# Attention on eight cores: two accumulator banks that change roles with each block of eight steps

## The chip, the cores and the metric

The kernel runs on the 8 cores of one Trainium2 chip. A pair of cores takes one batch element, each core one half of its tokens; no core talks to another. Each core has five engines with an instruction queue of their own: PE (TensorE: matmuls, transposes), DVE (VectorE), ACT (ScalarE), POOL (GpSimd) and SP (here only DMA issues). Engines order themselves with semaphores: `wait_ge` stops the engine that executes it, and everything behind it in that engine's program, until the count is reached. The time is the device time of the slowest core, in microseconds (us).

## The reference, cut to what matters

```python
def kernel_func(q, k):
    scores = jnp.einsum('bhqd,bhkd->bhqk', q, k) / jnp.sqrt(jnp.asarray(HD, q.dtype))
    w = jax.nn.relu(scores)
    return w / (jnp.sum(w, axis=-1, keepdims=True) + KERN_EPS)
...
qkv = (x @ w_qkv).reshape(Bx, Sx, H, 3 * HD)          # x: 4 x 1024 x 128, 16 heads of 8
...
out = jnp.einsum('bhqk,bhkd->bhqd', kernel_func(q, k), v)
out = out @ w_out + b_out
y = x + out                                            # then a layer norm of y
...
x = x + _L0_attn_a_ref(_layernorm(x, axis=-1), ...)
x = x + _L0_ffn_ref(_layernorm(x, axis=-1), ...)       # 8 routed and 2 shared experts
x = x + _L0_attn_b_ref(_layernorm(x, axis=-1), ...)    # a selective state-space layer
x = x + _L0_ffn_ref(_layernorm(x, axis=-1), ...)
```

The weights of attention are a relu of the scores, divided by their sum. The change lies in the first layer only.

## The kernel before, in words

Four stages follow each other on each core: attention (`attention`), the first experts (`ff1`), the state-space layer, the second experts. Attention computes all 1024 queries; the experts take them in two chunks of 512. The work on the first chunk up to its routing is woven into the second half of attention.

**Steps and blocks.** Attention has 64 steps (`STEPS`) in 8 blocks of `TB` = 8. A block is one half of the queries (blocks 0 to 3 the first half, 4 to 7 the second) and one group of 4 heads. Step m of a block takes one tile of 128 keys: `score(m)` makes the scores of the 4 heads by 512 queries in two pairs of heads (pairs 2m and 2m+1), each pair in one of `RING` = 3 score tiles of PSUM; ACT and DVE apply the relu (L275, L343) and write `w`, a ring of 6; `values(m)` multiplies `w` with the values and adds up over the block's 8 steps in the bank `psO` (L431). A row of ones beside the values gives the sum of the weights.

**PE's program** is the loop at L446: for each m first `score(m + 1)`, then the task of step m if it has one, then `values(m)`. Scores of pair u wait for the relu of pair u - 3, values for both relus of their step.

**Who does which relu.** Pair 2m is always ACT's. Pair 2m+1 is DVE's, except in the steps of `ACT_HAS_BOTH` (L110): 11, 23, and the step behind each stage that DVE does for the first chunk (40, 42, 44, 47, 50, 52, 54, 56, 58, 60).

**Tasks** (`misc_tasks`, L115) are the other work of PE in attention. All write the one bank `psM`. A projection (L453) makes q or k of one head group and one half of the tokens: ACT copies it to `raw` one step later, behind that step's relus (L308), and POOL splits it into a high and a low part (`split`, L203), which the scores then read. A turn (L435) transposes the sums of the block before: at the first step of block b+1, ACT copies `psO` to `oT` (`o_out`, L278), PE turns `oT` into `psM`, DVE normalises one step after the turn (L348). The other tasks are stages of the first chunk (`FIRST_CHUNK`, L103): heads turned and projected, the normalised x turned (`turn_xn`), `route`, `turn_parts`. Before each task PE waits on `free`: that the task before has been taken out of `psM`. At the first step of a block, `values` waits until `o_out` has emptied `psO` (L427).

**POOL's program** is one list: the 13 splits in the order of the projections, with a piece of the expert weights split behind each one from the fifth on (there are 8 pieces, L229 to L235), then constants of the state-space layer (L248 to L252), `zero_parts`, then the first chunk's stages `out_root`, `add_normed` (adds the normed attention output into x) and `in_root`, each of which waits for DVE.

**DVE's program** goes through the steps: its relu of step m, the normalising of a turn at step m - 1, then the stages of `FIRST_CHUNK` at step m. `in_stats` (step 46) first waits until `add_normed` has written x (L585).

Of the kernel before, what the change touches and what calls it, by code (L numbers as in the profile page):

```python
# [16 lines left out]
P = 128  # L17
TB = S // P
HALF = S // 2
HALVES = S // HALF  # L20
CT = HALF // P
H, HD = 16, 8
HG = 4
# [36 lines left out]
class Tokens:  # L60
# [27 lines left out]
    def norm(self, dve, t, out, src):  # L88
# [12 lines left out]


FIRST_CHUNK = dict(turn_heads=36, heads_out=37, project_heads=38, out_sum=39, out_stats=41, out_scale=43,  # L103
                   in_stats=46, in_norm=49, turn_xn=50, xn_out=51, xn_low=51, route=52, compare=53, rank=55, take=57, tanh=58,
                   shares=59, turn_parts=60, parts_out=61)
ON_DVE = "out_sum", "out_stats", "out_scale", "in_stats", "in_norm", "xn_low", "compare", "rank", "take", "shares"


# [3 lines left out]
PLACE = [sum(ON_ACT[v] == ON_ACT[u] for v in range(u)) for u in range(PAIRS)]  # L112


def misc_tasks():  # L115


    tasks = {}
    for g in range(1, GROUPS):
        at = (g - 1) * TB  # L120
        tasks[at], tasks[at + 1], tasks[at + 4] = ("project", "k", g, 0), ("project", "q", g, 0), ("project", "k", g, 1)
    for g in range(GROUPS):
        tasks[(GROUPS - 1 + g // 2) * TB + (0, 3)[g % 2]] = ("project", "q", g, 1)
    for b in range(BLOCKS - 1):
        tasks[(b + 1) * TB + (1 if b + 1 == GROUPS else 6)] = ("turn", b)
    for stage, m in FIRST_CHUNK.items():
        if stage in ("turn_heads", "project_heads", "turn_xn", "route", "turn_parts"):
            assert m not in tasks
            tasks[m] = ("first", stage)
    return tasks  # L130


def attention(nc, k, a, ff):

    with ExitStack() as ctx:
# [15 lines left out]
        oT = sb("oT", [P, 2, HALF])  # L151
        den, inv_den = sb("den", [P, CT, HG]), sb("inv_den", [P, CT, HG])
        scores = [pb(f"scores{j}", 2 * HALF) for j in range(RING)]
        psO, psM = pb("psO", HALF), pb("psM", HALF)
        ones_set = sem("ones_set")
        weights_loaded = sem("weights_loaded")
        xn_ready, xn_turned, xnT_ready = sem("xn_ready"), sem("xn_turned"), sem("xnT_ready")
# [4 lines left out]
        o_copied, o_turned, o_steps, o_done = sem("o_copied"), sem("o_turned"), sem("o_steps"), sem("o_done")  # L162
        block = ctx.enter_context(nc.Block())

        ff.psX = ff.psY = psM
        halves = [slice(h * HALF, (h + 1) * HALF) for h in range(HALVES)]
        tiles = [list(range(h * CT, (h + 1) * CT)) for h in range(HALVES)]
        tasks = misc_tasks()
        projects = [t for _, t in sorted(tasks.items()) if t[0] == "project"]

        FIRST = (("k", 0), ("q", 0), ("k", 1))
        first_place = (scores[1][:, 0:HALF], psM[:, :], scores[1][:, HALF:])
        low_of = {"k": 0, "q": 1}
        v_place = (psO[:, :], scores[2][:, 0:HALF])

        def wait_relu(eng, u):
            eng.wait_ge(act_relu if ON_ACT[u] else dve_relu, PLACE[u] + 1)
# [79 lines left out]
        @block.scalar  # L257
        def _(act):
            act.dma_start(k.ident[:, :], a["ident"]).then_inc(k.ident_loaded, 16)
            act.dma_start(k.minus_half[:, :], a["minus_half"]).then_inc(k.half_loaded, 16)  # L260
            for dst, name in ((w_qk["k"][:, :, :], "w_k"), (w_qk["q"][:, :, :], "w_q"), (w_v[:, :], "w_v"), (low_rows[:, :], "low_rows")):
                act.dma_start(dst, a[name]).then_inc(weights_loaded, 16)

            def v_out(h):

                act.wait_ge(ones_set, 1)
                act.wait_ge(v_projected, h + 1)
                out = v_in[:, h * CT:(h + 1) * CT, 0:H * VW].rearrange("p t (h c) -> p t h c", c=VW)[:, :, :, 0:HD]
                act.copy(out, v_place[h].rearrange("p (t h d) -> p t h d", t=CT, d=HD)).then_inc(v_ready, 1)

            def relu(u):
                act.wait_ge(scored, u + 1)
                if u >= W_RING:
                    act.wait_ge(valued, (u - W_RING) // 2 + 1)
                act.activation(w[:, u % W_RING], scores[u % RING][:, :].rearrange("p (h q) -> p h q", h=2), ACT.Relu,  # L275
                               scale=SCALE).then_inc(act_relu, 1)

            def o_out(b):  # L278
                act.wait_ge(valued, (b + 1) * TB)
                if b >= 2:  # L280
                    act.wait_ge(o_turned, b - 1)
                act.copy(oT[:, b % 2], psO[:, :]).then_inc(o_copied, 1)

            for h in range(HALVES):
                act.wait_ge(xn_turned, h + 1)
                act.copy(xnT[:, halves[h]], scores[0][:, halves[h]]).then_inc(xnT_ready, 1)
            for n in range(len(FIRST)):
                act.wait_ge(projected, n + 1)
                if n >= 2:
                    act.wait_ge(first_split, n - 1)  # L290
                act.copy(high[:, n % 2], first_place[n]).then_inc(high_ready, 1)
            v_out(0)
            v_out(1)
            done = 0
            for m in range(STEPS + 1):
                for u in (2 * m, 2 * m + 1):
                    if u < PAIRS and ON_ACT[u]:
                        relu(u)
                if m and m % TB == 0:
                    o_out(m // TB - 1)  # L300
                if m == STEPS // 2:
                    act.wait_ge(k.ssm_weights_loaded, k.ssm_weights_total)
                    act.activation(k.neg_a[:, :, :], k.a_log[:, :, :], ACT.Exp).then_inc(k.exp_a, 1)
                if tasks.get(m - 1, ("",))[0] == "project":
                    act.wait_ge(projected, len(FIRST) + done + 1)
                    if done >= 2:
                        act.wait_ge(later_split, done - 1)
                    act.copy(raw[:, done % 2], psM[:, :]).then_inc(raw_ready, 1)  # L308
                    done += 1
                for stage in ff.act_stages:  # L310
                    if FIRST_CHUNK[stage] == m:
                        ff.act_stages[stage](act, 0)
                if m == STEPS - 3:
                    act.preload_act_table_set("silu_and_others")

        @block.vector
        def _(dve):
# [29 lines left out]

            def normalise(b):  # L348

                t = psM[:, :].rearrange("p (t h c) -> p t h c", t=CT, h=HG)  # L350
                dve.wait_ge(o_turned, b + 1)
                step.did(dve.tensor_scalar(den[:, :, :], t[:, :, :, HD], KERN_EPS, None, ALU.add))
                step.wait(dve)
                step.did(dve.reciprocal(inv_den[:, :, :], den[:, :, :]))
                step.wait(dve)
                half, g = b // GROUPS, b % GROUPS
                out = k.heads[:, half * CT:(half + 1) * CT, g * HG * HD:(g + 1) * HG * HD].rearrange("p t (h d) -> p t h d", d=HD)
                dve.tensor_tensor(out, t[:, :, :, 0:HD], inv_den[:, :, :].unsqueeze(3).broadcast_to([P, CT, HG, HD]),
                                  ALU.mult).then_inc(o_done, 1)

            for m in range(STEPS + 1):
                for u in (2 * m, 2 * m + 1):
                    if u < PAIRS and not ON_ACT[u]:
                        relu(u)
                if tasks.get(m - 1, ("",))[0] == "turn":
                    normalise(tasks[m - 1][1])
                for stage in ff.dve_stages:
                    if FIRST_CHUNK[stage] == m:
                        ff.dve_stages[stage](dve, 0)
            normalise(BLOCKS - 1)  # L370

        @block.tensor
        def _(pe):
# [9 lines left out]
            pe.wait_ge(ones_set, 1)  # L383
            ones = v_in[:, 0:CT, 0:P]
            for _ in range(WARM_START):
                pe.matmul(psO[:, :], ones[:, 0], ones, start=True, stop=True)
            pe.wait_ge(k.ident_loaded, 16)
            for h in range(HALVES):
                pe.wait_ge(xn_ready, (h + 1) * CT)
# [31 lines left out]
            def values(m):  # L421

                g, kt, b = m // TB % GROUPS, m % TB, m // TB
                if kt == 0:
                    pe.wait_ge(v_ready, HALVES)
                    if b:
                        pe.wait_ge(o_copied, b)  # L427
                wait_relu(pe, 2 * m)
                wait_relu(pe, 2 * m + 1)
                for j in range(HG):  # L430
                    mm = pe.matmul(psO[j * STRIP:(j + 1) * STRIP, :], v_in[:, kt, (g * HG + j) * VW:(g * HG + j) * VW + STRIP], w[:, (2 * m + j // 2) % W_RING, j % 2],  # L431
                                   start=(kt == 0), stop=(kt == TB - 1))
                mm.then_inc(valued, 1)

            def turn(b):  # L435
                pe.wait_ge(o_copied, b + 1)
                for t in range(CT):
                    mm = pe.transpose(psM[:, t * P:(t + 1) * P], oT[:, b % 2, t * P:(t + 1) * P], k.ident[:, :])
                mm.then_inc(o_turned, 1)


# [4 lines left out]
            for m in range(STEPS):  # L446
                if m + 1 < STEPS:
                    score(m + 1)
                if m in tasks:
                    pe.wait_ge(*free)  # L450
                    kind, *which = tasks[m]
                    if kind == "project":
                        project(*which, psM[:, :]).then_inc(projected, 1)  # L453
                        made += 1
                        free = raw_ready, made
                    elif kind == "turn":
# [3 lines left out]
                    else:  # L460
                        if which[0] == "turn_heads":
                            pe.wait_ge(o_done, GROUPS)
                        ff.pe_stages[which[0]](pe, 0)
                        free = release[which[0]]
                values(m)
# [1072 lines left out]
```

## Time and profile before

| | |
|---|---|
| median of 3 runs | 434.29 us (433.52 to 434.38) |
| the profiled execution, its own time | 434.92 us |
| its span, first to last instruction, slowest core (core 1) | 433.1 us |
| spans of the 8 cores | 425.7 to 433.1 us |
| busy over the span: PE, DVE, ACT, POOL | 306.4, 310.4, 197.2, 202.2 us |
| attention's steps on core 1 | from about 24 to 150 us |

All rows below are of core 1. Times in rows count from the start of the span. A line such as L431 is a line of the kernel before. In a row of the order of time, the number in brackets is the time for which the engine stood idle just ahead of it, and what released it. The clock column is the granted clock of PE as a share of 2.4 GHz.

### The profile page before, as it was taken

How to read it: one execution, taken by the hardware profiler on the slowest of the kernel's cores; microseconds unless marked ns; L12 is line 12 of the kernel's file. 1: busy time of each engine (PE TensorE's matmuls, PEld its weight loads, DVE VectorE, ACT ScalarE, POOL GpSimd, SP SyncE). 2: the span in 40 equal slices, each digit the busy share in tenths (PEclk: the TensorE clock that was granted, in tenths of full speed). 3: DMA queues.
4: the chain of work that ended last, by engine and by line, in shares of the span. 5: the costliest groups of instructions: out<-in, count | busy, mean ns of one | idle time of the engine just before them, and what ended most of it. 6: DMA issues, size and time to landing. Idle time of an engine off the chain costs nothing. (4 is left out here: it accounts for less than half of the span.)

```text
span 433.1 us, 4466 instructions; the slowest of 8 cores (425.7 to 433.1 us)
## 1 busy us (share of the span) xinstructions
PE 306.4 (71%) x1439; PEld 139.3 (32%) x1439; DVE 310.4 (72%) x386; ACT 197.2 (46%) x299; POOL 202.2 (47%) x141
## 2 busy tenths in 40 slices
PE   4599999999998888998965557000155556668895
PEld 1232232333242265765521213000011112225672
DVE  4157466766666458866248999999999999965752
ACT  1267667666778634444254277413422224000452
POOL 3036666745300027446127665547755555251353
PEclk9599999999999989999998596755598885689997
DMA  5740000000000000000040311223723321000000
GB/s 100 201 120 2 2 1 2 0 2 2 0 2 3 0 2 0 0 2 0 0 104 27 96 43 54 77 73 73 170 98 100 97 102 65 2 0 0 0 2 25
DMA packets 15834, 17.83 MB, mean 41 GB/s; under 512 B 3521, under 2 KB 9218, under 8 KB 15810
## 3 DMA queue, kind: packets, MB, share of 16 engines
q1 hardware_dynamic: 14946, 16.88, 13.9%
q10 hardware_dynamic: 864, 0.66, 0.9%
q8 instruction: 12, 0.20, 0.2%
q14 instruction: 12, 0.10, 0.1%
HBM read 17.14 MB, written 0.39 MB: 40 GB/s over the span
## 5 line engine op out<-in xcount | busy, mean ns | idle before, releaser
L1336 DVE TENSOR_TENSOR_SCAN ssm_state<-ssm_decay,ssm_feed 128x1026 f32<-128x1026 f32 x32 | 107.4, 3386 | 0.0
L343 DVE TENSOR_SCALAR att_w<-att_scores 128x1024 f32<-128x1024 f32 x52 | 63.7, 1225 | 44.4 <-PE att_scores L417 44.0
L275 ACT ACTIVATE att_w<-att_scores 128x1024 f32<-128x1024 f32 x76 | 75.6, 1025 | 31.7 <-PE att_scores L417 31.7
L1394 PE MATMUL ssm_psY<-ssm_part,ident 128*128 128x512 f32 x56 | 40.1, 860 | 68.6 <-POOL ssm_part L1234 68.6
L776 POOL TENSOR_TENSOR ffn_hidden_low<-ffn_hidden,ffn_hidden_high 128x512 fp32r<-128x512 f32 x30 | 38.4, 1288 | 87.8 <-ACT ffn_hidden_high L797 87.8
L431 PE MATMUL att_psO<-att_w,att_v_in 128*32 128x512 f32 x512 | 68.0, 604 | 4.2 <-ACT att_w L275 2.2
L1234 POOL TENSOR_TENSOR ssm_part<-ssm_state,ssm_c_all 128x1024 f32<-128x1024 f32 x14 | 44.3, 3166 | 34.4 <-DVE ssm_state L1336 32.1
L1207 POOL TENSOR_TENSOR ssm_feed<-ssm_dx,ssm_b_all 128x1024 f32<-128x1024 f32 x13 | 43.0, 3327 | 23.5 <-DVE ssm_state L1336 23.5
L1394 PEld LDWEIGHTS ssm_psY<-ssm_part,ident 128*128 128x128 f32 x56 | 13.7, 266 | 94.3 <-POOL ssm_part L1234 82.0
L1288 ACT ACTIVATE ssm_decay<-ssm_delta,neg_a 128x512 f32<-128x512 f32 x64 | 42.3, 712 | 3.1 <-PEq L709 3.1
L417 PE MATMUL att_scores<-att_q,att_k 32*128 32x512 f32 x256 | 37.8, 495 | 1.4 <-ACT att_w L275 1.0
L417 PEld LDWEIGHTS att_scores<-att_q,att_k 32*128 32x128 f32 x256 | 17.0, 181 | 54.5 <-issue 49.3
L832 DVE TENSOR_TENSOR ffn_silu<-ffn_silu,ffn_psC 128x512 f32<-128x512 f32 x24 | 16.5, 686 | 21.3 <-PE ffn_psC L885 19.2
L1207 DVE TENSOR_TENSOR ssm_feed<-ssm_dx,ssm_b_all 128x1024 f32<-128x1024 f32 x19 | 31.7, 1669 | 0.0
L790 ACT ACTIVATE ffn_silu<-ffn_psP 128x512 f32<-128x512 f32 x30 | 18.0, 600 | 25.8 <-PE ffn_psP L657 25.7
L208 POOL TENSOR_SCALAR att_kept_high<-att_raw,att_low_rows 128x512 fp32r<-128x512 f32 x13 | 9.0, 692 | 40.9 <-ACT att_raw L308 40.8
L837 DVE TENSOR_TENSOR ffn_hidden<-ffn_silu,ffn_psG 128x512 f32<-128x512 f32 x30 | 20.5, 686 | 5.7 <-PE ffn_psG L657 4.8
L797 ACT CAST ffn_hidden_high<-ffn_hidden 128x512 fp32r<-128x512 f32 x30 | 18.6, 619 | 11.0 <-DVE ffn_hidden L837 10.0
L1286 ACT COPY ssm_feed<-ssm_carry 128x2 f32<-128x2 f32 x16 | 3.1, 193 | 44.2 <-issue 44.2
L431 PEld LDWEIGHTS att_psO<-att_w,att_v_in 128*32 128x32 f32 x512 | 10.4, 108 | 26.2 <-issue 20.8
L657 PE MATMUL ffn_psP<-ffn_xnT_high,w_high 128*128 128x512 f32 x30 | 15.7, 522 | 4.0 <-DVE ffn_hidden L837 2.7
L1293 ACT COPY ssm_carry<-ssm_state 128x2 f32<-128x2 f32 x16 | 3.1, 192 | 32.0 <-DVE ssm_state L1336 32.0
(230 smaller groups left out, 505.1 us busy)
## 6 DMA issues: line engine op xcount, KB each, us to landing
ssm_b_all<-bc_rows SPq DMA_DIRECT2D x32, 256.0 KB, 3.5
ssm_c_all<-bc_rows SPq DMA_DIRECT2D x14, 256.0 KB, 4.1
w<-in_fc SPq DMA_DIRECT2D x1, 1024.0 KB, 11.3
x<-in_x SPq DMA_DIRECT2D x2, 256.0 KB, 5.6
w<-in_fc SPq DMA_DIRECT2D x1, 512.0 KB, 6.0
conv_w<-in_conv_w SPq DMA_DIRECT2D x1, 512.0 KB
ssm_xs<-bc_rows SPq DMA_DIRECT2D x2, 256.0 KB, 6.8
att_w_k<-in_w_k ACTq DMA_DIRECT2D x1, 256.0 KB, 6.9
```

The source lines that it names most:

```text
L275: act.activation(w[:, u % W_RING], scores[u % RING][:, :].rearrange("p (h q) -> p h q", h=2), ACT.Relu, scale=SCALE).then_inc(act_relu, 1)
L343: dve.tensor_scalar(w[:, u % W_RING], scores[u % RING][:, :].rearrange("p (h q) -> p h q", h=2), SCALE, 0.0, ALU.mult, ALU.max).then_inc(d ...
L417: mm = pe.matmul(scores[u % RING][:, j * HALF:(j + 1) * HALF], qk["k"][r, g, kt * P:(kt + 1) * P], qk["q"][r, g, halves[half]], start=True ...
L431: mm = pe.matmul(psO[j * STRIP:(j + 1) * STRIP, :], v_in[:, kt, (g * HG + j) * VW:(g * HG + j) * VW + STRIP], w[:, (2 * m + j // 2) % W_RI ...
L776: pool.tensor_tensor(hidden_low[:, n % RING_H], hidden[:, n % RING_H], hidden_high[:, n % RING_H].bitcast(F32), ALU.subtract).then_inc(low ...
L797: act.copy(hidden_high[:, n % RING_H], hidden[:, n % RING_H]).then_inc(high_ready, 1)
L837: dve.tensor_tensor(hidden[:, n % RING_H], silu[:, s % 2], psG[s % 2][:, :], ALU.mult).then_inc(hidden_ready, 1)
L1207: eng.tensor_tensor(feed[:, i % SSM_RING, :, 1:], dx[:, :, halves[h]], b, ALU.mult).then_inc(pool_feed if FEED_ON_POOL[i] else dve_feed, 1)
L1234: eng.tensor_tensor(part_place(n), state[:, OWN_AT[n] % SSM_RING, :, 1:], c.unsqueeze(1).broadcast_to([P, MT, HALF]), ALU.mult).then_inc(p ...
L1288: act.activation(decay[:, i % SSM_RING, e, 1:], delta[:, e, halves[h]], ACT.Exp, scale=k.neg_a[:, e, n:n + 1]).then_inc(decay_ready, 1)
L1336: dve.tensor_tensor_scan(flat(state), flat(decay), flat(feed), 0.0, ALU.mult, ALU.add).then_inc(scanned, 1)
L1394: mm = pe.matmul(psY[e][:, :], k.ident[:, :], part_place(n)[:, e], start=False, stop=(n == SUM_ORDER[-1]))
```

## The change

The two accumulator banks become `psO[0]` and `psO[1]`. Block b adds up in `psO[b % 2]`; the other one, `psO[spare(m)]`, takes the projections, the turns and the first chunk's stages during that block. At the start of a block PE no longer waits for the copy of the block just ended, but for the block before that, and for the last task's result to have been taken. Each task waits for the copy of the block just ended, since it writes that block's bank. For this the first task of a block moves away from its first step: projections of k and q for the next group go from offsets 0, 1 and 4 to 1, 2 and 6, turns from 6 to 4 (or 5, or 1, by `TURN_AT`). The projections of q for the second half go from steps 24, 27, 32, 35 to 25, 27, 41, 43. `turn_xn`, `xn_out`, `xn_low`, `route`, `compare` and `rank` come one step later, and by `ACT_HAS_BOTH` the steps with both relus on ACT become 53, 55, 57 in place of 52, 54, 56.

```diff
--- before.py
+++ after.py
@@ -101,8 +101,9 @@
 
 
 FIRST_CHUNK = dict(turn_heads=36, heads_out=37, project_heads=38, out_sum=39, out_stats=41, out_scale=43,
-                   in_stats=46, in_norm=49, turn_xn=50, xn_out=51, xn_low=51, route=52, compare=53, rank=55, take=57, tanh=58,
+                   in_stats=46, in_norm=49, turn_xn=51, xn_out=52, xn_low=52, route=53, compare=54, rank=56, take=57, tanh=58,
                    shares=59, turn_parts=60, parts_out=61)
+TURN_AT = {2: 5, 3: 1, 4: 5, 5: 1, 6: 1}
 ON_DVE = "out_sum", "out_stats", "out_scale", "in_stats", "in_norm", "xn_low", "compare", "rank", "take", "shares"
 
 
@@ -112,17 +113,22 @@
 PLACE = [sum(ON_ACT[v] == ON_ACT[u] for v in range(u)) for u in range(PAIRS)]
 
 
+def spare(m):
+
+    return (m // TB + 1) % 2
+
+
 def misc_tasks():
 
 
     tasks = {}
     for g in range(1, GROUPS):
         at = (g - 1) * TB
-        tasks[at], tasks[at + 1], tasks[at + 4] = ("project", "k", g, 0), ("project", "q", g, 0), ("project", "k", g, 1)
+        tasks[at + 1], tasks[at + 2], tasks[at + 6] = ("project", "k", g, 0), ("project", "q", g, 0), ("project", "k", g, 1)
     for g in range(GROUPS):
-        tasks[(GROUPS - 1 + g // 2) * TB + (0, 3)[g % 2]] = ("project", "q", g, 1)
+        tasks[(GROUPS - 1 + g // 2 * 2) * TB + (1, 3)[g % 2]] = ("project", "q", g, 1)
     for b in range(BLOCKS - 1):
-        tasks[(b + 1) * TB + (1 if b + 1 == GROUPS else 6)] = ("turn", b)
+        tasks[(b + 1) * TB + TURN_AT.get(b, 4)] = ("turn", b)
     for stage, m in FIRST_CHUNK.items():
         if stage in ("turn_heads", "project_heads", "turn_xn", "route", "turn_parts"):
             assert m not in tasks
@@ -151,7 +157,7 @@
         oT = sb("oT", [P, 2, HALF])
         den, inv_den = sb("den", [P, CT, HG]), sb("inv_den", [P, CT, HG])
         scores = [pb(f"scores{j}", 2 * HALF) for j in range(RING)]
-        psO, psM = pb("psO", HALF), pb("psM", HALF)
+        psO = [pb(f"psO{j}", HALF) for j in range(2)]
         ones_set = sem("ones_set")
         weights_loaded = sem("weights_loaded")
         xn_ready, xn_turned, xnT_ready = sem("xn_ready"), sem("xn_turned"), sem("xnT_ready")
@@ -162,16 +168,18 @@
         o_copied, o_turned, o_steps, o_done = sem("o_copied"), sem("o_turned"), sem("o_steps"), sem("o_done")
         block = ctx.enter_context(nc.Block())
 
-        ff.psX = ff.psY = psM
         halves = [slice(h * HALF, (h + 1) * HALF) for h in range(HALVES)]
         tiles = [list(range(h * CT, (h + 1) * CT)) for h in range(HALVES)]
         tasks = misc_tasks()
         projects = [t for _, t in sorted(tasks.items()) if t[0] == "project"]
 
         FIRST = (("k", 0), ("q", 0), ("k", 1))
-        first_place = (scores[1][:, 0:HALF], psM[:, :], scores[1][:, HALF:])
+        first_place = (scores[1][:, 0:HALF], psO[1][:, :], scores[1][:, HALF:])
         low_of = {"k": 0, "q": 1}
-        v_place = (psO[:, :], scores[2][:, 0:HALF])
+        v_place = (psO[0][:, :], scores[2][:, 0:HALF])
+
+        def first_chunk_in(m):
+            ff.psX = ff.psY = psO[spare(m)]
 
         def wait_relu(eng, u):
             eng.wait_ge(act_relu if ON_ACT[u] else dve_relu, PLACE[u] + 1)
@@ -279,7 +287,7 @@
                 act.wait_ge(valued, (b + 1) * TB)
                 if b >= 2:
                     act.wait_ge(o_turned, b - 1)
-                act.copy(oT[:, b % 2], psO[:, :]).then_inc(o_copied, 1)
+                act.copy(oT[:, b % 2], psO[b % 2][:, :]).then_inc(o_copied, 1)
 
             for h in range(HALVES):
                 act.wait_ge(xn_turned, h + 1)
@@ -305,10 +313,11 @@
                     act.wait_ge(projected, len(FIRST) + done + 1)
                     if done >= 2:
                         act.wait_ge(later_split, done - 1)
-                    act.copy(raw[:, done % 2], psM[:, :]).then_inc(raw_ready, 1)
+                    act.copy(raw[:, done % 2], psO[spare(m - 1)][:, :]).then_inc(raw_ready, 1)
                     done += 1
                 for stage in ff.act_stages:
                     if FIRST_CHUNK[stage] == m:
+                        first_chunk_in(m)
                         ff.act_stages[stage](act, 0)
                 if m == STEPS - 3:
                     act.preload_act_table_set("silu_and_others")
@@ -347,7 +356,7 @@
 
             def normalise(b):
 
-                t = psM[:, :].rearrange("p (t h c) -> p t h c", t=CT, h=HG)
+                t = psO[b % 2][:, :].rearrange("p (t h c) -> p t h c", t=CT, h=HG)
                 dve.wait_ge(o_turned, b + 1)
                 step.did(dve.tensor_scalar(den[:, :, :], t[:, :, :, HD], KERN_EPS, None, ALU.add))
                 step.wait(dve)
@@ -366,6 +375,7 @@
                     normalise(tasks[m - 1][1])
                 for stage in ff.dve_stages:
                     if FIRST_CHUNK[stage] == m:
+                        first_chunk_in(m)
                         ff.dve_stages[stage](dve, 0)
             normalise(BLOCKS - 1)
 
@@ -383,7 +393,7 @@
             pe.wait_ge(ones_set, 1)
             ones = v_in[:, 0:CT, 0:P]
             for _ in range(WARM_START):
-                pe.matmul(psO[:, :], ones[:, 0], ones, start=True, stop=True)
+                pe.matmul(psO[0][:, :], ones[:, 0], ones, start=True, stop=True)
             pe.wait_ge(k.ident_loaded, 16)
             for h in range(HALVES):
                 pe.wait_ge(xn_ready, (h + 1) * CT)
@@ -423,19 +433,20 @@
                 g, kt, b = m // TB % GROUPS, m % TB, m // TB
                 if kt == 0:
                     pe.wait_ge(v_ready, HALVES)
-                    if b:
-                        pe.wait_ge(o_copied, b)
+                    pe.wait_ge(*free)
+                    if b >= 2:
+                        pe.wait_ge(o_copied, b - 1)
                 wait_relu(pe, 2 * m)
                 wait_relu(pe, 2 * m + 1)
                 for j in range(HG):
-                    mm = pe.matmul(psO[j * STRIP:(j + 1) * STRIP, :], v_in[:, kt, (g * HG + j) * VW:(g * HG + j) * VW + STRIP], w[:, (2 * m + j // 2) % W_RING, j % 2],
+                    mm = pe.matmul(psO[b % 2][j * STRIP:(j + 1) * STRIP, :], v_in[:, kt, (g * HG + j) * VW:(g * HG + j) * VW + STRIP], w[:, (2 * m + j // 2) % W_RING, j % 2],
                                    start=(kt == 0), stop=(kt == TB - 1))
                 mm.then_inc(valued, 1)
 
             def turn(b):
                 pe.wait_ge(o_copied, b + 1)
                 for t in range(CT):
-                    mm = pe.transpose(psM[:, t * P:(t + 1) * P], oT[:, b % 2, t * P:(t + 1) * P], k.ident[:, :])
+                    mm = pe.transpose(psO[b % 2][:, t * P:(t + 1) * P], oT[:, b % 2, t * P:(t + 1) * P], k.ident[:, :])
                 mm.then_inc(o_turned, 1)
 
 
@@ -448,9 +459,11 @@
                     score(m + 1)
                 if m in tasks:
                     pe.wait_ge(*free)
+                    if m >= TB:
+                        pe.wait_ge(o_copied, m // TB)
                     kind, *which = tasks[m]
                     if kind == "project":
-                        project(*which, psM[:, :]).then_inc(projected, 1)
+                        project(*which, psO[spare(m)][:, :]).then_inc(projected, 1)
                         made += 1
                         free = raw_ready, made
                     elif kind == "turn":
@@ -460,6 +473,7 @@
                     else:
                         if which[0] == "turn_heads":
                             pe.wait_ge(o_done, GROUPS)
+                        first_chunk_in(m)
                         ff.pe_stages[which[0]](pe, 0)
                         free = release[which[0]]
                 values(m)
```

## Rows read from the trace of the kernel before

**Rows 1.** Busy time by stretch: start:end, length, busy of each engine (instructions), clock, DMA.

```profile
24.00:150.00 126.00, 120.03 (x859) 37.97 (x857) 78.18 (x118) 90.24 (x105) 54.10 (x60) 1.00 0.02 6
150.00:223.00 73.00, 65.40 (x263) 44.01 (x263) 42.17 (x102) 31.55 (x55) 31.89 (x29) 0.98 0.03 8
```

The order of the engines in these two rows is PE, PE's weight loads, DVE, ACT, POOL.

**Rows 2.** PE in order of time, around attention's end: start, length, engine, line.

```profile
150.49 0.63 PE L438 MATMUL att_psM<-ident,att_oT 128*128 128x128 f32 x4 [0.79 <-ACT att_oT L282]
152.42 0.77 PE L657 MATMUL ffn_psP<-ffn_xnT_high,w_high 128*128 128x512 f32 x1 [1.30 <-PEq L135]
```

**Rows 3.** PE's waits inside attention: total us, times, longest.

```profile
PE att_psO L431 <- ACT att_oT L282: 1.9, 2, 0.9
```

**Rows 4.** PE in order of time, scores of steps 3 to 6 (a projection in step 4).

```profile
31.14 0.50 PE L417 MATMUL att_scores<-att_q,att_k 32*128 32x512 f32 x4
...
32.57 0.69 PE L417 MATMUL att_scores<-att_q,att_k 32*128 32x512 f32 x4
...
34.19 0.50 PE L417 MATMUL att_scores<-att_q,att_k 32*128 32x512 f32 x4
...
36.67 0.51 PE L417 MATMUL att_scores<-att_q,att_k 32*128 32x512 f32 x4
```

**Rows 5.** All engines in order of time, steps 40 to 44.

```profile
102.87 0.50 PE L417 MATMUL att_scores<-att_q,att_k 32*128 32x512 f32 x4
...
103.42 1.94 ACT L275 ACTIVATE att_w<-att_scores 128x1024 f32<-128x1024 f32 x2 [1.68 <-PE att_scores L417]
...
105.93 1.07 PE L431 MATMUL att_psO<-att_w,att_v_in 128*32 128x512 f32 x8 [0.94 <-ACT att_oT L282]
...
106.93 0.50 PE L417 MATMUL att_scores<-att_q,att_k 32*128 32x512 f32 x4
...
109.55 1.07 PE L431 MATMUL att_psO<-att_w,att_v_in 128*32 128x512 f32 x8 [0.51 <-ACT att_w L275]
...
110.54 0.50 PE L417 MATMUL att_scores<-att_q,att_k 32*128 32x512 f32 x4
```

**Rows 6.** POOL in order of time, from its last weight piece to the sum into x.

```profile
92.38 0.72 POOL L215 CAST w_high<-w 128x640 fp32r<-128x640 f32 x1
93.18 1.56 POOL L217 TENSOR_TENSOR w_low<-w,w_high 128x640 fp32r<-128x640 f32 x1
96.51 0.69 POOL L208 TENSOR_SCALAR att_kept_high<-att_raw,att_low_rows 128x512 fp32r<-128x512 f32 x1 [1.77 <-ACT att_raw L308]
...
98.52 2.79 POOL L248 TENSOR_TENSOR conv_w<-in_w,conv_w 128x256 f32<-128x256 f32 x4
...
102.01 0.52 POOL L527 MEMSET ffn_parts<- 128x512 bf16 x1
107.74 1.02 POOL L86 TENSOR_TENSOR ffn_out_rstd<-ffn_out_var_eps,minus_half 128x4 f32<-128x4 f32 x1 [5.21 <-DVE ffn_out_var_eps L80]
111.52 1.42 POOL L541 TENSOR_SCALAR ffn_yn<-ffn_yn,ffn_out_rstd 128x128 f32<-128x128 f32 x4 [2.75 <-DVE ffn_yn L580]
113.02 1.28 POOL L544 TENSOR_TENSOR x<-x,ffn_yn 128x512 f32<-128x512 f32 x1
```

**Rows 7.** All engines in order of time: `in_stats` on DVE, then step 48.

```profile
115.89 0.86 DVE L74 BATCH_NORM_STATS2 ffn_in_stats<-x 128x6 f32<-128x128 f32 x4
...
117.20 0.17 DVE L80 TENSOR_SCALAR ffn_in_var_eps<-ffn_in_moments 128x4 f32<-128x4 f32 x1
...
118.38 1.22 DVE L343 TENSOR_SCALAR att_w<-att_scores 128x1024 f32<-128x1024 f32 x1 [0.32 <-PE att_scores L417]
...
120.05 1.07 PE L431 MATMUL att_psO<-att_w,att_v_in 128*32 128x512 f32 x8
```

**Rows 8.** PE alone by stretch: start:end, length, busy (instructions), clock, DMA.

```profile
8.00:10.60 2.60, 0.00 (x0) 0.66 0.39 55
17.40:22.30 4.90, 4.90 (x6) 0.50 1.11 313
...
152.40:155.70 3.30, 3.28 (x10) 0.51 0.02 5
```

## The prediction

> **What bounds the kernel now.** I read the busy time by stage first. Until 150 us (attention) PE is busy 120 of 126 us, while DVE, ACT and POOL have 78, 90 and 54 [rows 1]. Only attention is edited. PE takes the last turn at 150.5 and the experts' first product at 152.4 [rows 2]; every later stage needs this output, so what attention ends later goes on to the end nearly one for one.
>
> Next, the waits: inside attention PE waited 1.9 us in two places for the copy of the sums bank at L282 [rows 3]. Those are the waits that the swap of banks touches.
>
> Then PE's work in order of time. A plain step (scores of the next step, values of its own) takes 1.43 us; the next plain one takes 1.62, for half of its scores wait 0.19 for ACT's relu; a step with a projection takes 2.48 [rows 4], so the projection costs 1.05. A turn costs 0.6 [rows 2]. From step 40 on some steps give both relus to ACT: they start 0.55 after the scores and take 1.94, and from the scores of step 42 to its values are 109.55 - 106.93 = 2.62 us, 0.51 of it idle. Steps 41 and 42 together take 3.61 instead of 3.05 [rows 5]. So PE has spare time there, which it has not in steps 24 to 39.
>
> **The change, part by part.**
>
> (a) Bank roles. At step 40 the values start at 105.93 and waited for the copy [rows 5]. The two relus alone would hold them until 102.87 + 2.62 = 105.49. So the freed bank is worth 0.44 us there, not the 0.94 that the row names, and the copy still stands before the next relu on ACT. At step 56 the wait goes whole, as the doubled relus move from 52, 54, 56 to 53, 55, 57, but three of them (57, 58, 60) then stand close. I take -0.5 for steps 48 to 63 together. The new wait of a block's first values for the last task costs nothing: that task's projection stands at offset 6 and is copied at offset 7.
>
> (b) Projections at offsets 1, 2, 6, turns at 4. PE's work is the same, and my count of the 0.19 waits (one per two plain steps in a row) is twelve either way. At step 11 ACT has both relus; a projection now stands at step 10 and covers the idle time: by the pair 41 and 42 that gives 3.61 - 3.05, about -0.5.
>
> (c) Two projections of q go from steps 32 and 35 to 41 and 43. Before step 40 that is -2.1 for PE. After it the pair 41 and 42 takes 1.43 + 1.05 + 1.43 = 3.91 against 3.61, so the first costs 0.3 in place of 1.05. By (b) and (c) the scores of step 41 start at 102.87 + 1.43 - 2.5 = 101.8, those of step 42 at 104.0, of step 44 at 107.9, of step 45 at 110.6 (projection and a 0.19 wait), of step 47 at 114.25 (with the fourth turn), of step 49 at 114.25 + 2.62 + 1.0 = 117.9, as 47 has both relus on ACT.
>
> (d) What queues behind them. POOL's program has one order: all thirteen splits, a weight piece behind each from the fifth to the twelfth, then L248 to L252 (constants of the state space), the zeroing of `parts`, and only then `out_root`, `add_normed` and `in_root` of the first chunk. Before, the last split began at 96.51, all was done at 102.53, and POOL stood idle 5.21 us until 107.74 [rows 6]. Now:
> - Projection of step 41: PE 104.45 to 105.5. ACT copies it behind the two relus of step 42 (104.0 + 0.55 + 1.94 = 106.5): done at 107.05.
> - POOL: its split 98.52 - 96.51 = 2.01, its piece 93.18 + 1.56 - 92.38 = 2.36 [rows 6]: 111.45.
> - Projection of step 43: PE 108.55 to 109.6; ACT, again behind two relus, copies it by 110.95. Split 111.45 to 113.45.
> - Constants and zeroing 102.53 - 98.52 = 4.01: 117.45. `out_root` 1.02: 118.5. `add_normed` 113.02 + 1.28 - 111.52 = 2.78 [rows 6]: x is ready at about 121.3; it was at 114.30.
>
> `in_stats` stays at step 46. DVE reaches it at about 115.0 (relu of step 46, the moved normalising) and waits for x until 121.3. Behind it on DVE is the relu of step 48, which the values of step 48 and the scores of step 50 need. `in_stats` takes 117.37 - 115.89 = 1.48 and a relu 1.22 [rows 7]: values of step 48 at 121.3 + 1.48 + 1.22 + 0.1 = 124.1, against 120.05 [rows 7]. Without the stall they would start at 117.9 + 0.43 = 118.35. So PE loses 5.75 us and stands 4.05 behind before. A slip of half a step in the start of the chain moves it 0.7 either way.
>
> (e) The clock. PE would be idle from 118.4 to 124.1. Nearest rows: with PE idle the clock's mean from 8.0 to 10.6 was 0.66, on its way from full to half (1.2 GHz); it stayed at half for 4.9 us of PE work at 17.4 and for 3.3 us after the thin stretch ahead of 152.4 [rows 8]. Half of that is lost: 1.65 to 2.45. It is 0 if the clock holds, the lower end. I take 1.8, by the shorter row, whose work stands between other full work. The other moves (turns at 49 and 57, four stages of the first chunk one step later) carry the same work. At the very end the last values wait for a DVE relu that the sixth turn used to cover: +0.2.
>
> PE's clock was 1.00 through the 126 us of dense work [rows 1]. The Trainium skill (TensorE: Matmul & The Clock Gate, Part 1) tells of a limiter that takes a die to 13/16 of the clock once three of its cores run dense matmuls. By it attention's 120 us of PE work would take some 28 us longer in either kernel, and packing it denser would cost more. The row speaks against it here, so no case below has it.
>
> Sum: 4.05 - 0.5 + 0.2 + 1.8 = +5.55 us. The profiled execution took 434.9 us (span 433.1 and 1.8 around it), 0.6 above the median of 434.3. On that median: 439.8.
>
> **The rivals.**
>
> 1. No stall, because x is ready before DVE wants it. Then (a) to (c) are a gain: 118.35 against 120.05 is -1.7 at step 48, -0.3 more later, so 432.3. It decides if x is ready by about 116.5, which asks POOL's 14.3 us from the copy at 107.05 to be 5 us shorter. Each link has its row and the order stands in the code [rows 6]. This is the other side. Chance 0.11.
> 2. The stall is there but the clock stays at 2.4 GHz: +3.75, so 438.0. For it: when the clock falls has some play. Against it: the idle time would be longer than the one ahead of 10.6 us, in which it fell [rows 8]. The Trainium skill (same page and part) says that the default state is throttled and activity lifts it, by which this rival falls out. Chance 0.13.
> 3. The stall is longer or the slow stretch dearer: POOL's chain begins a step later (+1.5) or the clock stays down for a second stretch of 3.3 us (+1.65): about 441.5 to 443. Chance 0.09.
> 4. Stall and gains cancel: the chain is 4 us shorter than I have it. Nothing speaks for it but play: 434.3. Chance 0.02.
>
> **How the numbers follow.** The forecast (stall, then the slow clock) has 0.65: 439.8, alone 438.6 to 441.2 (chain 0.7 either way, clock 1.65 to 2.45). With rival 2 and part of rival 3: 437.2 to 441.8. That leaves out rivals 1 and 4 and half of 3, under 0.2. A measurement of this kernel can tell 0.2% (0.9 us) from no change. Slower: 0.65 + 0.13 + 0.09 = 0.87; faster 0.11; same 0.02.
>
> **What would show it.** In the profile after: one wait of PE of 5 to 6 us, the values L431 for DVE's relu; DVE idle some 6 us ahead of `in_stats`, for POOL's x; POOL with no gap from the split of step 41 to the sum into x, which ends near 121; PE's waits for the copy at L282 gone but for the last turn; the clock at half for 3 to 5 us from the values of step 48; scores of step 41 some 2.5 us earlier. I am wrong if x is ready before DVE gets to `in_stats`, which a shorter chain on POOL or a later DVE would bring.

## The result, and the profile after

The changed kernel takes 440.18 us (median of 8, 439.06 to 440.62), the kernel before 433.73 beside it (8 runs): a ratio of 1.0151, 95% interval 1.0133 to 1.0169. It is slower by 6.45 us; 5.55 were forecast.

The profiled execution took 439.5 us with a span of 437.7, only 4.6 above the span of before. The slowest core of before was one whose first scores started late, at 24.45 us; the eight cores of that execution start between 18.6 and 24.5, as their loads land, and those of the new one between 19.4 and 23.0. So I compare attention from its first scores (L417 before, L427 now) to its last turn, core by core. Before, this takes 126.0 to 126.1 us on all eight. Behind it both slowest cores need 282.6 us: 433.1 - 150.49 [rows 2] and 437.7 - 155.09.

First and last instruction of that stretch on core 2 of the changed kernel, and the values of step 48 with the scores ahead and behind, in order of time:

```profile
22.97 0.50 PE L427 MATMUL att_scores<-att_q,att_k 32*128 32x512 f32 x4
...
100.80 0.70 PE L427 MATMUL att_scores<-att_q,att_k 32*128 32x512 f32 x4
102.00 1.07 PE L442 MATMUL att_psO<-att_w,att_v_in 128*32 128x512 f32 x8 [0.50 <-ACT att_w L283]
102.99 0.82 PE L427 MATMUL att_scores<-att_q,att_k 32*128 32x512 f32 x4
...
117.21 0.51 PE L427 MATMUL att_scores<-att_q,att_k 32*128 32x512 f32 x4
123.17 1.94 PE L442 MATMUL att_psO<-att_w,att_v_in 128*32 128x512 f32 x8 [5.46 <-DVE att_w L352]
125.04 0.80 PE L427 MATMUL att_scores<-att_q,att_k 32*128 32x512 f32 x4
...
155.09 0.63 PE L449 MATMUL att_psO<-ident,att_oT 128*128 128x128 f32 x4 [0.79 <-ACT att_oT L290]
```

Attention now takes 132.1 us on this core, and 132.0 to 133.3 on the eight, 132.55 in the mean: 6.46 more, which is the whole of the measured difference. The wait for the sums' copy at steps 40 and 56 [rows 3, 5] is gone. One wait for DVE is there in its place. PE's waits over attention (total, times, longest):

```profile
PE att_psO L442 <- DVE att_w L352: 5.9, 2, 5.5
PE att_psO L442 <- ACT att_w L283: 2.0, 5, 0.5
PE att_scores L427 <- ACT att_w L283: 1.0, 2, 0.7
PE att_psO L449 <- ACT att_oT L290: 0.8, 1, 0.8
```

POOL on the same core, the stretch that answers to [rows 6]:

```profile
106.05 0.69 POOL L216 TENSOR_SCALAR att_kept_high<-att_raw,att_low_rows 128x512 fp32r<-128x512 f32 x1 [22.25 <-ACT att_raw L316]
...
108.05 0.78 POOL L223 CAST w_high<-w 128x640 fp32r<-128x640 f32 x1
...
110.44 0.73 POOL L216 TENSOR_SCALAR att_kept_high<-att_raw,att_low_rows 128x512 fp32r<-128x512 f32 x1
...
112.49 2.80 POOL L256 TENSOR_TENSOR conv_w<-in_w,conv_w 128x256 f32<-128x256 f32 x4
...
116.48 1.03 POOL L86 TENSOR_TENSOR ffn_out_rstd<-ffn_out_var_eps,minus_half 128x4 f32<-128x4 f32 x1
117.61 1.42 POOL L555 TENSOR_SCALAR ffn_yn<-ffn_yn,ffn_out_rstd 128x128 f32<-128x128 f32 x4
119.11 1.26 POOL L558 TENSOR_TENSOR x<-x,ffn_yn 128x512 f32<-128x512 f32 x1
```

POOL stands idle for 22 us until the projection of step 41 arrives, and then has no gap until x is ready at 120.37. DVE's side, which answers to [rows 7]:

```profile
107.52 3.80 DVE L594 SCALAR_TENSOR_TENSOR ffn_yn<-ffn_y,ffn_out_moments,gamma 128x128 f32<-128x128 f32 x4
...
120.40 0.87 DVE L74 BATCH_NORM_STATS2 ffn_in_stats<-x 128x6 f32<-128x128 f32 x4 [6.13 <-POOL x L558]
...
121.80 2.35 DVE L352 TENSOR_SCALAR att_w<-att_scores 128x1024 f32<-128x1024 f32 x2
```

DVE waits 6.13 us for x ahead of `in_stats`; its relu of step 48 comes behind it, and with it the values of step 48 on PE. PE alone by stretch (length, busy, granted clock), first core 2, then core 3:

```profile
117.70:119.00 1.30, 0.01 (x4) 1.00 0.00 0
119.00:120.00 1.00, 0.00 (x0) 0.98 0.00 0
120.00:123.10 3.10, 0.00 (x0) 0.50 0.00 0
123.10:126.30 3.20, 3.13 (x15) 0.50 0.00 0
126.30:128.00 1.70, 1.70 (x15) 0.86 0.00 0
```

```profile
114.20:119.60 5.40, 0.01 (x3) 0.63 0.00 0
119.60:125.80 6.20, 6.14 (x28) 0.50 0.01 3
125.80:128.00 2.20, 2.20 (x20) 0.99 0.00 0
```

The clock falls to half (1.2 GHz) within the wait. Core 2 has it back after some 3.6 us of work (the 3.20 of the row at 0.50, and by the mean of 0.86 over the next 1.70 some 0.5 more), core 3 after 6.2. Over all eight it is 3.3 to 4.2 us on five cores and 6.1 to 6.3 on three. That is why attention takes 132.0 to 132.3 us on five cores and 133.2 to 133.3 on cores 3, 6 and 7.

### The profile page after: what moved, and what is told of

It is laid out like the page before. It is cut to its first block and busy times, and to the rows that moved or that the text cites. A ratio compares the mean times of both kernels' runs of the same rounds, so it can differ in the third digit from the quotient of the medians.

```text
span 437.7 us, 4479 instructions; the slowest of 8 cores (433.9 to 437.7 us)
## 1 busy us (share of the span) xinstructions
PE 309.6 (71%) x1439; PEld 139.5 (32%) x1439; DVE 312.9 (71%) x386; ACT 197.1 (45%) x299; POOL 204.4 (47%) x141
## 5 line engine op out<-in xcount | busy, mean ns | idle before, releaser
L442 PE MATMUL att_psO<-att_w,att_v_in 128*32 128x512 f32 x512 | 69.1, 611 | 7.9 <-DVE att_w L352 5.9
L1221 POOL TENSOR_TENSOR ssm_feed<-ssm_dx,ssm_b_all 128x1024 f32<-128x1024 f32 x13 | 45.2, 3493 | 21.3 <-DVE ssm_state L1350 21.3
L427 PE MATMUL att_scores<-att_q,att_k 32*128 32x512 f32 x256 | 38.7, 500 | 1.4 <-ACT att_w L283 1.0
L427 PEld LDWEIGHTS att_scores<-att_q,att_k 32*128 32x128 f32 x256 | 17.3, 183 | 55.7 <-issue 51.0
L811 ACT CAST ffn_hidden_high<-ffn_hidden 128x512 fp32r<-128x512 f32 x30 | 18.6, 619 | 11.0 <-DVE ffn_hidden L851 10.0
```

The costliest lines, as they stand in the source:

```text
L427: mm = pe.matmul(scores[u % RING][:, j * HALF:(j + 1) * HALF], qk["k"][r, g, kt * P:(kt + 1) * P], qk["q"][r, g, halves[half]], start=True ...
L442: mm = pe.matmul(psO[b % 2][j * STRIP:(j + 1) * STRIP, :], v_in[:, kt, (g * HG + j) * VW:(g * HG + j) * VW + STRIP], w[:, (2 * m + j // 2) ...
L1221: eng.tensor_tensor(feed[:, i % SSM_RING, :, 1:], dx[:, :, halves[h]], b, ALU.mult).then_inc(pool_feed if FEED_ON_POOL[i] else dve_feed, 1)
```

## The experiments

The theory: the late projections put POOL's constants between the last split and the stages that make x; DVE waits for x in `in_stats`, its next relu is late, PE stands idle, and its clock falls. Rivals: the loss is in the bank roles or in the new places of the tasks; DVE is slow by itself; the clock costs nothing. Totals are told against the kernel before on the same chip; their 95% intervals are some 0.8 to 1.1 us to either side, within which each agrees with what attention's length gives, so differences under 1 us are read from attention alone. Attention's length is from the first scores to the last turn, on all eight cores; it differs by at most 0.2 us between the cores of a kernel, but for the kernels with the long wait and one core of experiment 1.

**1. POOL's constants ahead of the last two splits**, in the full change:

```diff
             for n in range(len(projects)):
+                if n == len(projects) - 2:
+                    pool.wait_ge(k.ssm_weights_loaded, k.ssm_weights_total)
+                    for t in range(MC):
+                        pool.tensor_tensor(k.conv_w[:, t], k.in_w[:, :], k.conv_w[:, t], ALU.mult).then_inc(k.made_ready, 1)
...
+                    ff.zero_parts(pool)
                 split(n)
...
-            pool.wait_ge(k.ssm_weights_loaded, k.ssm_weights_total)
...
-            ff.zero_parts(pool)
             for stage in ff.pool_stages:
```

> The full change, with POOL's constants of the state space and the zeroing ahead of the last two splits. Queue theory (the constants stand between the last split and the roots): x is ready 4.0 us sooner, DVE still waits some 2.2 us ahead of in_stats, PE's one long wait shrinks from 5.5 to about 1.6 us and the clock stays at 1.0 after it. Attention from its first scores to its last turn then takes about 126.5 us (132.0 to 133.3 after the change, 126.1 before), total about 434. Rival (PE waits for DVE because DVE itself is slowed, or the new task places cost the time): nothing changes, about 440.

434.74 us, ratio to before 1.0029 (1.0008 to 1.0050). Attention takes 126.5 us on seven cores and 127.9 on one, core 2. PE's waits on core 5, and the values of step 48 on core 2:

```profile
PE att_psO L443 <- DVE att_w L353: 1.9, 2, 1.5
```

```profile
115.40 1.94 PE L443 MATMUL att_psO<-att_w,att_v_in 128*32 128x512 f32 x8 [1.48 <-DVE att_w L353]
```

The first of the two waits is the stall, 1.5 us of it left (the other 0.4 stands at the last step). DVE still waits 2.15 us for x. On core 2 the clock did not stay up, as had been expected: it was 1.00 until 115.0, then 0.59 for 1 us and 0.50 from 116.0 to 118.0, so these values take 1.94 us in place of 1.07. DVE's `out_scale` is as slow here as in the changed kernel (3.8 us against 1.13 before) while nearly all of the loss is gone, so that slowness is not the cause either. A reorder of POOL's list alone takes back nearly the whole loss, so it is not in the bank roles or the places of PE's tasks.

**2. The late projections alone**, in the kernel before:

```diff
-        tasks[(GROUPS - 1 + g // 2) * TB + (0, 3)[g % 2]] = ("project", "q", g, 1)
+        tasks[(GROUPS - 1 + g // 2 * 2) * TB + (g // 2, 3)[g % 2]] = ("project", "q", g, 1)
```

> The kernel before, with only the two late projections of q moved from steps 32 and 35 to 41 and 43 (one bank for the sums, one for the tasks as before). Queue theory: this alone makes the stall, as POOL's list stays the same; x is ready some 14 us after the copy of step 41, PE waits 5 to 6 us in the values of step 48 and the half clock follows: +6 to +7.5 us, about 440.5. Rival (the swap of banks or the new offsets make the loss): 432 to 434.

441.26 us, ratio 1.0186 (1.0162 to 1.0209); attention 133.8 to 134.5 us, 8.1 more than before. PE and DVE on core 7, waits and order of time:

```profile
PE att_psO L431 <- DVE att_w L343: 6.1, 1, 6.1
PE att_psO L431 <- ACT att_oT L282: 1.9, 2, 0.9
```

```profile
122.25 0.87 DVE L74 BATCH_NORM_STATS2 ffn_in_stats<-x 128x6 f32<-128x128 f32 x4 [6.80 <-POOL x L544]
```

This one line of the diff makes the whole loss and more: with the rest of the change beside it attention is 1.6 us shorter again. The total is 7.9 us above before (433.35 in this comparison), a little more than the 6 to 7.5 that were expected.

**3. The late projections undone**, in the full change:

```diff
-        tasks[(GROUPS - 1 + g // 2 * 2) * TB + (1, 3)[g % 2]] = ("project", "q", g, 1)
+        tasks[(25, 27, 34, 35)[g]] = ("project", "q", g, 1)
```

> The full change with the two late projections of q back in the first half of their block, at steps 34 and 35. Queue theory: no stall, POOL is done with its constants by about 103 us; the swap of banks saves a little: attention about 125.7 us against 126.1, total 433.3 or 0.4 us less than before. Rival (bank roles or offsets make the loss): 438 to 440.

433.93 us, ratio 1.0009 (0.9989 to 1.0029), which is no difference. Attention takes 125.9 us on all cores, 0.2 less than before. Core 3, PE's only wait for DVE, and `in_stats`, now without a wait:

```profile
PE att_psO L442 <- DVE att_w L352: 0.4, 1, 0.4
```

```profile
109.60 1.13 DVE L594 SCALAR_TENSOR_TENSOR ffn_yn<-ffn_y,ffn_out_moments,gamma 128x128 f32<-128x128 f32 x4
...
115.79 0.86 DVE L74 BATCH_NORM_STATS2 ffn_in_stats<-x 128x6 f32<-128x128 f32 x4
```

So the bank roles with the new places of the other tasks are worth 0.2 us of attention, and do no harm.

**4. The wait filled with products of constants**, in the full change, to hold the clock:

```diff
+FILL = 5
...
                         pe.wait_ge(o_copied, b - 1)
+                if m == 48:
+                    for _ in range(FILL):
+                        pe.matmul(psO[b % 2][:, :], v_in[:, 0, 0:P], v_in[:, 0:CT, 0:P], start=True, stop=True)
                 wait_relu(pe, 2 * m)
```

> The full change, with five products of constants (128x128 by 512, 1.05 us each at the full clock) on PE ahead of the values of step 48, into the bank that these values then overwrite; the result is unchanged. It fills the 5.5 us for which PE waits. Clock theory: the stall stays (values of step 48 still 5.5 us late), but PE goes on at 1.0 behind it, which gives back 1.5 us on some cores and 2.6 on others: about 438.1. Rival (the clock costs nothing, the whole loss is the wait): 440.2. If the filler outlasts the wait, up to 0.5 us more.

436.86 us, ratio to before 1.0084 (1.0065 to 1.0102), 1.2 below the expected 438.1. Attention takes 130.4 to 130.5 us on every core, close to what was expected (1.5 and 2.6 us given back): 1.5 to 1.8 less than the five cores of the full change, 2.7 to 2.8 less than the other three, 2.08 in the mean. Core 5, PE in order of time:

```profile
118.15 4.56 PE L442 MATMUL att_psO<-att_v_in 128*128 128x512 f32 x10
123.69 1.07 PE L446 MATMUL att_psO<-att_w,att_v_in 128*32 128x512 f32 x8 [0.98 <-DVE att_w L353]
```

Its first scores start at 23.50, so the values of step 48 come 100.2 us behind them, as in the full change on core 2 (123.17 - 22.97 = 100.20). The stall is the same and only the clock differs (1.00 behind the wait, on core 0):

```profile
123.00:126.00 3.00, 2.37 (x20) 1.00 0.02 5
126.00:129.00 3.00, 2.90 (x27) 1.00 0.00 0
```

So 2.1 us of attention's 6.5 are the clock; the other 4.4 are the wait, less what PE had gained ahead of it.

**5. POOL's list in the order in which its results are wanted**, in the full change: as in 1, and

```diff
+                if n == len(projects) - 1:
+                    for stage in ("out_root", "add_normed"):
+                        ff.pool_stages[stage](pool, 0)
                 split(n)
...
-                    for piece in islice(weights, 1):
+                    for piece in islice(weights, 2 if n == len(projects) - 3 else 1):
...
-            for stage in ff.pool_stages:
-                ff.pool_stages[stage](pool, 0)
+            ff.pool_stages["in_root"](pool, 0)
```

> The full change, with POOL's list in the order in which its results are wanted: constants and zeroing, and the last weight piece, ahead of the split of step 41; out_root and add_normed ahead of the last split, which only the scores of step 56 need. Queue theory: x is ready by about 114.5 us, DVE does not wait for it, PE's long wait is gone; attention takes about 124.9 us against 126.1 before and 126.5 with the constants alone moved, total about 432.2 (1.2 under the kernel before). Rival (the change has another loss besides POOL's queue, in the new places of the tasks): attention stays at 126 or more.

433.08 us, ratio 1.0003 (0.9978 to 1.0028). Attention takes 125.1 us on all cores, 0.94 less than before and 7.4 less than with the full change. POOL and DVE on core 1:

```profile
107.32 0.69 POOL L216 TENSOR_SCALAR att_kept_high<-att_raw,att_low_rows 128x512 fp32r<-128x512 f32 x1 [15.98 <-ACT att_raw L319]
...
109.33 1.08 POOL L86 TENSOR_TENSOR ffn_out_rstd<-ffn_out_var_eps,minus_half 128x4 f32<-128x4 f32 x1
110.51 1.41 POOL L558 TENSOR_SCALAR ffn_yn<-ffn_yn,ffn_out_rstd 128x128 f32<-128x128 f32 x4
112.00 1.28 POOL L561 TENSOR_TENSOR x<-x,ffn_yn 128x512 f32<-128x512 f32 x1
113.26 0.69 POOL L216 TENSOR_SCALAR att_kept_high<-att_raw,att_low_rows 128x512 fp32r<-128x512 f32 x1
```

```profile
115.16 0.86 DVE L74 BATCH_NORM_STATS2 ffn_in_stats<-x 128x6 f32<-128x128 f32 x4
```

The late projections now do what PE's rows promise, since x is ready 1.9 us before DVE wants it. Attention is shorter by 0.7 us than with the projections early (experiment 3). In the total this can't be seen: 432.2 was expected, and the runs of either kernel spread over more than 3 us, so it is not shown to beat the kernel before.

**6. The old wait put back** on top of experiment 5:

```diff
-                    if b >= 2:
-                        pe.wait_ge(o_copied, b - 1)
+                    if b:
+                        pe.wait_ge(o_copied, b)
```

> As the run before, but the first values of each block wait for the copy of the block just ended, as in the kernel before; the banks still change roles. It prices the wait that the change removes. If it is worth what the idle time of the old profile says (1.9 us) or more, since the new offsets leave a block's first step without a task: attention 1.5 to 2.2 us longer than in the run before. Rival, by my working of step 40 (other waits stand behind it): 0.4 us a boundary at two places only, some 0.8 us.

433.16 us, ratio 0.9997 (0.9978 to 1.0017). Attention 126.4 to 126.6 us, 1.27 more than in 5. Core 2, PE in order of time, two of the block starts:

```profile
40.59 1.06 PE L445 MATMUL att_psO<-att_w,att_v_in 128*32 128x512 f32 x8 [0.23 <-issue]
...
103.45 1.07 PE L445 MATMUL att_psO<-att_w,att_v_in 128*32 128x512 f32 x8 [1.20 <-ACT att_w L286]
```

The copy costs 0.2 to 0.4 us of waiting at six block starts, and 1.20 in place of 0.50 at step 40 (1.04 on other cores), where it ends on ACT at 103.09, though the row names the relu. These waits add up to 2.7 us on core 2, of which 1.4 reach the end of attention; a part is made good behind each block start, where the next scores wait less for ACT. The price lies between both expectations. The freed bank is worth 1.3 us of attention in the new order, more than the 0.44 us at step 40 that the prediction gave it in the old one. That it is because a block's first step now has no task to cover the copy is argued from the program; no run isolates it.

**7. `in_stats` one step later**, on top of experiment 1:

```diff
-                   in_stats=46, in_norm=49, turn_xn=51, xn_out=52, xn_low=52, route=53, compare=54, rank=56, take=57, tanh=58,
+                   in_stats=47, in_norm=49, turn_xn=51, xn_out=52, xn_low=52, route=53, compare=54, rank=56, take=57, tanh=58,
```

> The first experiment (constants ahead of the last two splits) with in_stats at step 47 in place of 46; by the rule of the step behind a stage, ACT then has both relus of step 48 and DVE those of 47. DVE's next relu behind in_stats is that of step 49, one step later. Queue theory: x comes at the same time, but the wait on it no longer reaches PE: attention 1.0 to 1.4 us shorter than the 126.5 of the first experiment, total 0.5 to 1 under it. Rival: ACT, with two relus and the copy of the sums in step 48, makes a wait of the same size in its place.

433.10 us, ratio 0.9992 (0.9974 to 1.0010). Attention takes 125.3 us on all cores, 1.25 less than the usual 126.5 of experiment 1, as expected. DVE and PE on core 6:

```profile
118.39 0.87 DVE L74 BATCH_NORM_STATS2 ffn_in_stats<-x 128x6 f32<-128x128 f32 x4 [1.05 <-POOL x L559]
...
119.58 1.07 PE L443 MATMUL att_psO<-att_w,att_v_in 128*32 128x512 f32 x8 [0.51 <-ACT att_w L284]
...
121.91 1.07 PE L443 MATMUL att_psO<-att_w,att_v_in 128*32 128x512 f32 x8
```

DVE still waits 1.05 us for x, and PE no longer notices: the first relu behind `in_stats` is wanted a step later. The wait of the same size on ACT, the rival, did not come: PE waits only 0.51 us for ACT's relu in the values of step 48. It is the place of the wait in DVE's queue that made it PE's.

## Why the forecast came out as it did

**The main step (d) held.** Counted from the first scores, x was to be ready at 121.3 - 24.45 = 96.85 us, and was at 120.37 - 22.97 = 97.40. POOL's chain from its first late split to x was to take 14.2 us and took 14.3. PE was to idle 5.75 us and idled 5.5 in the values of step 48. Experiments 1, 2, 3 and 5 put the cause in POOL's order: late projections alone make the loss, and either moving them back or moving POOL's constants takes it away. Rival 1 (no stall) is what experiment 5 had to build on purpose.

**The clock (e)** was put at 1.8 and is 2.08 in the mean, by experiment 4, in two sizes: 1.5 to 1.8 and 2.7 to 2.8, the second above the bound of 2.45, as half the clock lasted 6.2 us on core 3 and the longest row of before had 4.9 [rows 8]. Rival 2 (the clock holds) is out, and rival 3's second half, a longer slow stretch, came true in part: on three cores of eight it cost some 1.2 us more than on the others.

**The step that missed is (b).** It was to gain 0.5 us before step 40, and gained nothing. The scores of step 41 start 100.80 - 22.97 = 77.83 us behind the first ones, where before it was 104.30 - 24.45 = 79.85: 2.0 sooner and not 2.5, and 2.1 of that are the two projections gone. Step 11 did gain (its idle 0.52 is gone), but the scores that wait for ACT's relu, which I had counted as twelve either way, are 14 before and 18 after up to there, and wait 2.6 against 3.2 us in all. Four of them stand just behind a block's start: there ACT's next relu is late by the copy of the sums (at step 32, the one shown, by the exponential of L311 too, which stands there in both kernels), and the task that used to cover it has moved on. Their excess over 0.50 us adds up to 0.6, which is what step 11 gained and more. This is read from the rows; no run isolates it. One of these, on core 2, with what holds ACT (order of time of ACT and of PE):

```profile
86.47 0.59 ACT L290 COPY att_oT<-att_psO 128x512 f32<-128x512 f32 x1 [0.19 <-PE att_psO L442]
86.95 0.23 ACT L311 ACTIVATE neg_a<-a_log 128x32 f32<-128x32 f32 x1
87.08 1.02 ACT L283 ACTIVATE att_w<-att_scores 128x1024 f32<-128x1024 f32 x1
```

```profile
87.81 0.84 PE L427 MATMUL att_scores<-att_q,att_k 32*128 32x512 f32 x4
```

The scores last 0.84 in place of 0.50. So the copy that no longer holds the values of a block's first step (a) holds the next step's scores through ACT, which the sum had left out before step 40. As (d) starts from there, x came 0.5 late by it, and the values of step 48 are 4.60 behind before and not 4.05 (100.20 against 120.05 - 24.45 = 95.60).

**Part (a) and the small terms** were put at -0.5 + 0.2 from step 48 on. Experiment 4 has the change without the slow clock: 154.0 - 123.69 = 30.3 us from these values to the last turn, against 150.49 - 120.05 = 30.4 before. So -0.1 to -0.15 in place of -0.3. The 0.2 at the end is seen as a wait of 0.4 us for DVE's relu at the last step, which the sixth turn used to cover.

Term by term, on the mean of the eight cores: 0.48 by (b), 0.28 by the clock, 0.15 by (a); 6.46 in place of 5.55. All three misses have the same sign. The total lies 0.4 us above the forecast value and the difference 0.9 above the forecast one; that the total is the nearer of the two is luck, as its reference (434.3) was 0.6 above today's.

## What to carry to other kernels

When a task is moved later on one engine, follow its output through the whole program of the engine that takes it next: what stands behind it there moves too, even where that engine is idle half of the time (POOL idled 22 us and was still late). And before a wait is moved or made longer, ask which relu, copy or scan stands behind it in the same queue and when the busiest engine wants that one; a step later it may be free. A long wait on PE costs more than its length: here the half clock cost 2.1 us on top of 5.5 us of idle time.

## What the runs showed of the hardware that I had not expected

DVE's four `out_scale` instructions (L580 before, L594 after; both inputs of each lie in SBUF) took 1.13 us in the kernel before and in experiment 3, with POOL idle beside them, and 3.8 in the changed kernel, 3.8 to 4.1 in experiments 1, 2, 4 and 7, where POOL works through a split and a weight piece in the same time. With POOL's split ending 0.6 us into them, as in experiment 5, they took 1.52 (1.8 in experiment 6):

```profile
108.79 1.52 DVE L597 SCALAR_TENSOR_TENSOR ffn_yn<-ffn_y,ffn_out_moments,gamma 128x128 f32<-128x128 f32 x4
```

POOL's operations beside them did not get longer by more than 0.1 us (the piece 0.78 + 1.56 against 0.72 + 1.56 [rows 6]). The Trainium skill (SBUF — State Buffer, "SBUF: two separate sides") says that a DVE operation with two SBUF inputs and a POOL operation that reads SBUF take a shared pair of ports in turns, each for a whole instruction. These rows agree: on core 2 of the changed kernel the four end at 108.26, 108.98, 110.62 and 111.31, and POOL's instructions beside them at 108.11, 108.83, 110.47 and 111.17, each 0.14 to 0.15 us ahead; the third lasts 1.72 us beside a POOL instruction of 1.56. No run here isolates it, and here it cost PE nothing that shows.

The half clock behind a wait of one and the same length (5.44 to 5.47 us on all cores) lasted 3.3 to 4.2 us of work on five cores and 6.1 to 6.3 on three. And a wait of 1.48 us on PE, the same within 0.02 us on all cores of experiment 1, was followed by the half clock on one core of eight: how long the wait is does not by itself tell what it costs.
